# Two blocks of a fused kernel merged into one with new engine orders

### What is the reference?

```python
x = x + _L0_cond_ref(fside, cond[:, None, :], x, 5120)   # softmax, scale, top-k mask of ones
x = x + _L1_cond_ref(x, cond[:, None, :], W_emb, b_emb, g_norm, W_qkv, g_q, g_k, W_out)
x = x + _L2_cond_ref(cond, x, W_ih, W_hh, b_ih, b_hh)    # GRU over 512 steps
x = x + _L3_cond_ref(x, cond, ada_w, ada_b, qkv_w, qkv_b, out_w, out_b, ffn_w1, ffn_b1, ffn_w2, ffn_b2)

def _L0_cond_ref(emb_s, emb_t, attention_weights, k):
    adj = emb_s * emb_t * softmax(attention_weights) / sqrt(n)
    adj = adj.at[:, diag, diag].set(-inf)
    return ones at the top k entries of adj.reshape(g, n * n), zeros elsewhere

def _L1_cond_ref(x, emb, W_emb, b_emb, g_norm, W_qkv, g_q, g_k, W_out):   # 16 heads of 32
    scale, shift = split(emb @ W_emb + b_emb)
    xn = _rms_norm(x, g_norm) * (1.0 + scale) + shift
    q, k, v = split(xn @ W_qkv)
    q, k = _rms_norm(q, g_q), _rms_norm(k, g_k)
    o = softmax(q @ k.T * d ** -0.5) @ v
    return o + o @ W_out

def _L3_cond_ref(x, timestep_embed, ada_w, ada_b, ...):
    shift1, scale1, gate1, shift2, scale2, gate2 = split(timestep_embed @ ada_w + ada_b)
    ...
```

### Which lines change?

The two blocks become one, `first_phase`. Behind the search the work goes by row tiles: ties are found, ranked within each row by a scan that starts at zero, compared with what is still allowed, and added, all on VectorE; each tile is squared, scaled by ScalarE, turned into one of two banks, modulated and split, and projected, while the next tiles are still being summed. TensorE, ScalarE and VectorE each have a written-out order. Of the modulation columns those of the two gates stay ahead of the heads, 32 others are summed four at a time in the first eight heads, and their results are added behind the heads. The last value projection runs in the first head. The 40 constant turns behind the turned rows are left out, the 34 ahead of the output projection stay. q and k rows use five banks in place of six, and `raw` holds two row tiles in place of four. The classes above the function are moved and not changed, but for `Heads` and `GroupedHeads`, which now take their buffers from a room; the small constant of the row norm is now a bias in the square root.

```diff
-def topk_phase(nc, X, const, x_in, side, cond, jobs, a, mod, room, given, dit_mod, gates_dram, spare):
+def first_phase(nc, X, const, x_in, side, cond, jobs, a, mod, room, given, dit_mod, gates_dram, spare, w_qkv, w_out, pool_jobs):
...
-    BESIDE, BEFORE_TIES = 3, 8
+    V_BANK = (3, 4, 0, 5)
+    BESIDE, BEFORE_TIES = 3, 15
...
+        banks = m.ps("banks", [P, 8, D])
+        bank = [banks[:, i] for i in range(6)]
+        x_bank = [banks[:, 6 + i] for i in range(2)]
...
+        LATE, GATES = (2, 3), (4, 5)
...
+        out_of = [bank[n % 5] if n < first_v else bank[V_BANK[t]] for n, (t, j) in enumerate(projections)]
...
        @block.sync
+            def load_chunk(i):
+                j = CHUNKS[i]
                 w = a["ada_w_turned"][j] if i in ON_VECTOR else ada_w[:, :, j * D:(j + 1) * D]
                 sp.dma_start(ada[i], w).then_inc(ada_loaded[i], 16)
-                if i == 0:
-                    for n in range(split.SLOTS):
-                        split.load(sp, n)
+
+            load_chunk(0)
+            for n in range(split.SLOTS):
+                split.load(sp, n)
+            load_chunk(1)
+            for i in GATES:
+                load_chunk(i)
+            for j, g in enumerate(("L1_cond_g_q", "L1_cond_g_k")):
+                sp.dma_start(g_qk[:, j, :], a[g].rearrange("(o d) -> o d", o=1).broadcast_to([P, DH]))\
+                  .then_inc(cond_loaded, 16)
             for n in range(split.SLOTS, len(split.pieces)):
                 split.load(sp, n)
+            for i in LATE:
+                load_chunk(i)
+            sp.wait_ge(split.lo_done, len(split.pieces))
+            for j in range(pool_split.SLOTS):
+                pool_split.load(sp, j)
...
        @block.scalar
...
+            def row_squares(t):
                 act.wait_ge(x_done, t + 1)
-                act.activation(squares[:], X[:, t, :], ACT.Square, accum_out=ss[:, t:t + 1]).then_inc(squared, 1)
+                act.activation(squares, X[:, t, :], ACT.Square, accum_out=ss[:, t:t + 1]).then_inc(squared, 1)
                 act.wait_ge(squared, t + 1)
-            act.wait_ge(ms_made, 1)
-            act.activation(rstd[:], ss[:], ACT.Sqrt).then_inc(root_made, 1)
-            act.wait_ge(rstd_made, 1)
-            for t in range(TT // 2, TT):
+                act.activation(rstd[:, t:t + 1], ss[:, t:t + 1], ACT.Sqrt, scale=1.0 / D, bias=eps[:]).then_inc(root_made, 1)
+
+            def norm_rows(t):
+                act.wait_ge(rstd_made, t + 1)
                 act.activation(xn[:, t, :], X[:, t, :], ACT.Identity, scale=rstd[:, t:t + 1]).then_inc(xn_made, 1)
+
+            def modulate(t):
+                act.wait_ge(xn_turned, t + 1)
+                for k in range(KD):
+                    ins = act.activation(y32[:, t, k * P:(k + 1) * P], x_bank[t % 2][:, k * P:(k + 1) * P], ACT.Identity,
+                                         scale=mod[:, k, 0:1], bias=mod[:, KD + k, 0:1])
+                ins.then_inc(y_made, 1)
+
+            def row_high(t):
+                act.wait_ge(y_made, t + 1)
+                act.activation(yh[:, :, t * P:(t + 1) * P], y32[:, t, :].rearrange("p (k c) -> p k c", k=KD), ACT.Copy)\
+                   .then_inc(yh_made, 1)
+
+            act.wait_ge(eps_made, 1)
+            row_squares(0)
+            norm_rows(0)
             act.wait_ge(mod_made, 2)
+            modulate(0)
+            row_squares(1)
+            row_high(0)
+            norm_rows(1)
+            modulate(1)
+            row_high(1)
+            row_squares(2)
+            square(0)
+            norm_rows(2)
+            square(1)
+            modulate(2)
+            row_squares(3)
+            root(0)
+            square(2)
+            row_high(2)
+            norm_rows(3)
+            square(3)
+            modulate(3)
+            root(1)
+            row_high(3)
+            high_part(0, 0)
+            high_part(0, 1)
+            square(4)
+            square(5)
+            low_again(0, 0)
+            high_part(1, 0)
+            root(2)
+            square(6)
+            high_part(1, 1)
+            low_again(0, 1)
+            low_again(1, 0)
+            square(7)
+            high_part(2, 0)
+            high_part(2, 1)
+            root(3)
+            low_again(1, 1)
+            low_again(2, 0)
+            act.preload_act_table(ACT.Exp)
+            high_part(3, 0)
+            high_part(3, 1)
+            low_again(2, 1)
+            low_again(3, 0)
+            low_again(3, 1)
+            high_values(0)
+            high_values(1)
+            copy_q(0)
+            high_values(2)
+
...
        @block.gpsimd
...
+            hs.credits(pool)
+            pool.memset(vh[:, :, :, DH:DH + 2], 1.0).then_inc(sums_ready, 1)
+            pool.memset(vl[:, :, :, DH:DH + 2], 0.0).then_inc(sums_ready, 1)
+            pool.wait_ge(qkv_ready, len(projections))
+            pool.wait_ge(lo4_again, 2 * TT)
+            pool.wait_ge(gate_added, 2)
+            for j in range(len(pool_split.pieces)):
+                pool_split.cut(pool, j)
...
        @block.tensor
...
+            def late_column(i, f):
+                if f == 0:
+                    pe.wait_ge(ada_loaded[LATE[i]], 16)
+                for k in range(KD):
+                    mm = pe.matmul(late_bank[:, i, f:f + 1], ada[LATE[i]][:, k, f * P:(f + 1) * P], c_T[:, k, :],
+                                   start=(k == 0), stop=(k == KD - 1))
+                mm.then_inc(late_cols, 1)
+
             columns = iter([(f, k) for f in range(2 * KD) for k in range(KD)]
-                           + [(i, f, k) for i in here for f in range(KD) for k in range(KD)])
+                           + [(i, f, k) for i in GATES for f in range(KD) for k in range(KD)])
 
...
+            def turn_qk(h):
+
+                pe.wait_ge(q_copied, h + 1)
+                pe.wait_ge(k_copied, h + 1)
+                if 0 < h <= len(LATE) * KD:
+                    late_column((h - 1) // KD, (h - 1) % KD)
+                for i, src in enumerate((q4, k4)):
+                    for t in range(TT):
+                        mm = pe.transpose(q_bank[i][:, t * P:(t + 1) * P],
+                                          src[:, t, h, :, :].rearrange("p f d -> p (f d)"),
+                                          const["ident16"][:])
+                mm.then_inc(qk_turned, 1)
+
+            def prefix(t):
+                pe.wait_ge(ranked, t + 1)
+                mm = pe.matmul(pref[t], const["below"][:], ties[:, t:t + 1], start=True, stop=(t == 0))
+                for s in range(t):
+                    mm = pe.matmul(pref[t], const["ones32"][:], ties[:, s:s + 1], start=False, stop=(s == t - 1))
+                mm.then_inc(pref_ready, 1)
+
+            def turn_rows(t):
+                pe.wait_ge(xn_made, t + 1)
+                if t >= 2:
+                    pe.wait_ge(y_made, t - 1)
+                for k in range(KD):
+                    mm = pe.transpose(x_bank[t % 2][:, k * P:(k + 1) * P], xn[:, t, k * P:(k + 1) * P], const["ident"][:])
+                mm.then_inc(xn_turned, 1)
+
+            def project(n):
+                t, j = projections[n]
+                if j == 0:
+                    pe.wait_ge(yl_made, t + 1)
+                bank_of = [i % 5 for i in range(first_v)] + list(V_BANK)
+                last = max((i for i in range(min(n, first_v)) if bank_of[i] == bank_of[n]), default=None)
+                if last is not None:
+                    pe.wait_ge((normed, q_gained)[last % 2], last // 2 + 1 if last % 2 == 0 else 2 * (last // 2 + 1))
+                if n == len(projections) - 1:
+                    pe.wait_ge(gate_rows_made, 1)
+                for k in range(KD):
+                    mm = products(pe, out_of[n],
+                                  (yh[:, k, t * P:(t + 1) * P], yl[:, k, t * P:(t + 1) * P]),
+                                  (w_qkv[0][:, k, j * D:(j + 1) * D], w_qkv[1][:, k, j * D:(j + 1) * D]),
+                                  k == 0, k == KD - 1)
+                mm.then_inc(qkv_ready, 1)
+
+            prefix(0)
             beside(BEFORE_TIES)
-            pe.wait_ge(ties_counted, TT)
-            pe.matmul(pref, const["below"][:], ties[:], start=True, stop=False)
-            for s in range(1, TT):
-                mm = pe.matmul(pref[:, s:TT], const["ones32"][:], ties[:, 0:TT - s], start=False, stop=(s == TT - 1))
-            mm.then_inc(pref_ready, 1)
-            for c in columns:
-                (emb_column if len(c) == 2 else ada_column)(*c)
-            pe.wait_ge(xn_made, TT)
+            prefix(1)
+            turn_rows(0)
+            prefix(2)
+            turn_rows(1)
+            project(0)
+            prefix(3)
+            project(1)
+            beside(2 * KD * KD)
+            turn_rows(2)
+            project(2)
+            project(3)
+            turn_rows(3)
+            for n in range(4, 7):
+                project(n)
+            pe.wait_ge(gate_added, 2)
```

(229 more changed lines are left out.)

983 lines of the change are left out of this document (393 added, 590 removed).

### Where does the old version spend its time?

The page is one execution under the profiler, slowest core; times in us unless marked ns, Lnnn a source line. Parts: engine busy times, 40 slices in busy tenths (PEclk is TensorE's granted clock), DMA queues, the critical chain, the costliest instruction groups (busy, mean ns, idle before and its releaser), DMA issues.

```text
span 1790.0 us, 125144 instructions; the slowest of 8 cores (1783.9 to 1790.0 us)
## 1 busy us (share of the span) xinstructions
PE 1718.2 (96%) x53340; PEld 1573.4 (88%) x53340; DVE 1405.9 (79%) x8937; ACT 1144.5 (64%) x6523; POOL 104.9 (6%) x87
## 2 busy tenths in 40 slices
PE   3798889999999999999999999999999999999998
PEld 3665656999999999999999999999999999846667
DVE  6968963888888888888888888888777777857752
ACT  6548845667777777777776777776666666535533
POOL 1017900000000000000000000000000000030001
PEclk9999999999999999999999999999999999999999
DMA  8102200111111111111111111213600000004202
GB/s 262 51 28 54 64 14 14 48 60 48 60 54 53 60 48 59 48 59 59 48 59 48 60 53 54 59 48 61 211 1 1 1 1 1 1 24 142 95 25 83
DMA packets 62628, 99.18 MB, mean 55 GB/s; under 512 B 6120, under 2 KB 39152, under 8 KB 61808
## 3 DMA queue, kind: packets, MB, share of 16 engines
q1 hardware_dynamic: 62448, 97.38, 17.6%
HBM read 71.67 MB, written 25.69 MB: 54 GB/s over the span
## 4 chain that ended last, share of the span: by engine, by line
PE 83%; DVE 2%; ACT 1%; issue 0%; DVEq 0%
PE gru_banks L1592 35%; PE gru_banks L1603 34%; PE gru_banks L609 4%; PE gru_banks L611 4%; PE gru_banks L610 4%; PE gru_banks L1875 1%; PE gru_banks L837 1%; DVE dit_head_nmax L879 0%; DVE beside_room L2207 0%; PE gru_banks L616 0%; ACT x_room L858 0%; DVE dit_stats L2189 0%; DVE x_room L2266 0%; DVE x_room L889 0%; PE gru_banks L1343 0%
## 5 line engine op out<-in xcount | busy, mean ns | idle before, releaser
L1592 PE MATMUL gru_banks<-gru_state_parts,w_hh_room 128*128 128x32 f16 x24576 | 968.5, 177 | 2.4 <-DVE gru_state_parts L1751 1.3
L1603 PE MATMUL gru_banks<-gru_state_parts,w_hh_room 128*128 128x32 f16 x24576 | 924.2, 176 | 0.9 <-issue 0.9
L1592 PEld LDWEIGHTS gru_banks<-gru_state_parts,w_hh_room 128*128 128x128 f16 x24576 | 805.0, 96 | 4.1 <-issue 1.7
L1603 PEld LDWEIGHTS gru_banks<-gru_state_parts,w_hh_room 128*128 128x128 f16 x24576 | 796.2, 96 | 1.1 <-issue 1.1
L1673 ACT ACTIVATE gru_banks<-gru_banks 128x2 f32<-128x2 f32 x512 | 80.4, 157 | 209.4 <-DVE gru_banks L1746 209.3
L1696 ACT ACTIVATE gru_hist_room<-gru_state 128x4 f32<-128x4 f32 x512 | 107.8, 211 | 157.6 <-DVE gru_state L1751 157.6
L1751 DVE TENSOR_TENSOR_SCAN gru_state_parts<-gru_banks,gru_keep_and_old 128x6 f16<-128x6 f32 x1024 | 173.3, 169 | 39.2 <-ACT gru_banks L1691 0.7
L1746 DVE TENSOR_TENSOR_SCAN gru_banks<-gru_given_gates,gru_banks 128x6 f32<-128x6 f32 x512 | 89.4, 175 | 125.2 <-PE gru_banks L1603 125.2
L1746 DVE TENSOR_TENSOR_SCAN gru_z_in<-gru_given_gates,gru_banks 128x6 f32<-128x6 f32 x1024 | 162.0, 158 | 0.1
L1751 DVE TENSOR_TENSOR_SCAN gru_state<-gru_banks,gru_keep_and_old 128x6 f32<-128x6 f32 x1024 | 156.7, 153 | 0.0
L1688 ACT ACTIVATE gru_z_gate<-gru_z_in 128x2 f32<-128x2 f32 x512 | 104.0, 203 | 15.6 <-DVE gru_z_in L1746 0.2
(11 more groups left out here) (320 smaller groups left out, 2589.1 us busy)
## 6 DMA issues: line engine op xcount, KB each, us to landing
gru_given_w<-in_L_cond_qkv_w SPq DMA_DIRECT2D x48, 256.0 KB, 3.0
w_qk_parts<-gru_parts_w SPq DMA_DIRECT2D x32, 256.0 KB, 2.1
gru_given_w<-in_L_cond_ffn_w SPq DMA_DIRECT2D x32, 256.0 KB, 3.1
w_parts<-gru_parts_w SPq DMA_DIRECT2D x32, 256.0 KB, 2.5
beside_room<-w_qk_parts SPq DMA_DIRECT2D x16, 512.0 KB, 4.0
w_v_parts<-gru_parts_w SPq DMA_DIRECT2D x16, 256.0 KB, 2.5
gru_given_w<-in_L_cond_out_w SPq DMA_DIRECT2D x16, 256.0 KB, 3.0
w_out_parts<-gru_parts_w SPq DMA_DIRECT2D x16, 256.0 KB, 2.4
```

What stands on the lines that cost most here:

```text
L1592: mm = pe.matmul(columns[:, j, 0], w_hh[1][:, k, c:c + P], parts[:, par, 0, k, :, LAST].broadcast_to([P, COPIES]), start=opens, stop=False ...
L1603: mm = pe.matmul(columns[:, j, :, 0:COPIES // 2], w_hh[0][:, k, c:c + P], parts[:, par, :, k, :, LAST].broadcast_to([P, 2, COPIES // 2]), ...
```

### What were the times without the change?

| what | value |
| --- | --- |
| median of 3 runs | 1789.73 us (1788.96 to 1790.68) |
| profiled execution, its time / span of the slowest core | 1791.72 us / 1790.0 us |
| spans of the eight cores | 1783.9 to 1790.0 us |
| granted TensorE clock of the cores | 0.997 to 1.000 |
| PE / DVE / ACT / POOL busy | 96% / 79% / 64% / 6% |
| share of the GRU's products (L1592, L1603) in the chain that ended last | 35% and 34% |

### What was expected?

From the first projections on, TensorE was taken as the bound. First scores 8 us earlier, less 3 us charged to the heads, gave 5 us, or 1785 us; predicted 1784.5 us, between 1778.5 and 1789.5.

### Faster or slower?

The edit hardly moved the run time (+0.18%).

The changed kernel takes 1793.27 us (median of 18 runs; the kernel before 1789.79 us in the same sittings). The ratio is 1.0018, with an interval of 1.0010 to 1.0026: slower, by some 3 us. The prediction said 1784.5 us, between 1778.5 and 1789.5.

What follows compares the result with a forecast made beforehand.

Steps and rivals of the forecast that it cites:

- The first projection: Behind the found threshold: about twelve VectorE and ScalarE steps, 13 us, so projecting starts at 95 us instead of 112.6.
- The first scores: Start of the first head: at about 138 us instead of 146.20 us, 8 us earlier.
- the columns left between the projections: On TensorE, among the eight q and k projections: 32 modulation columns, put at 7 us.
- The price of a column: TensorE's time per modulation column: 0.22 us, with 64 columns counted in 13.79 us.
- the 32 late columns: Modulation columns run in eight heads: 0.22 us each, 7 us.
- the columns and the last value projection together: Work added to the heads: charged 3 us, as TensorE's slack takes perhaps two thirds.
- TensorE's slack: In the heads, TensorE busy 17.24 of 20 us beside VectorE's 19.05: takes perhaps two thirds of the added work.
- the value projection in the first head: The last value projection, run inside the first head: 2.6 us.
- Everything behind the heads only moves: From the end of the heads to the kernel's end: the work shifts in time, with no cost or gain counted.
- The strongest way to the other side: Constants gone, projections start at half speed, norm-stage waits, late columns fully paid: 10 us back, 1793 us; slower given 0.12.

### Why was the prediction wrong?

The forecast was 1784.5 us, 5 us less than before; measured were 1793.3 us, 3 us more. The kernel became slower mainly because TensorE stands still for 2.5 us in place of 1.7 us where the merged block ends. Behind that stand its clock falls to 0.50 at about 252 us on all eight cores, and on four of the eight in the trace (74 of 104 core records) to 0.81 from about 264 to 424 us. With 14 constant turns that shorten the stand to 1.8 us, 6 of 80 core records had the low clock; the runs with all cores at full clock took 1787.1 us, 2.6 us less than the kernel before (1789.7), though over all its runs (median 1788.3 us) no difference from before can be claimed. With the stand lengthened to 2.5 us in the old kernel, 34 of 80 records had the low clock where none of 144 beside it had, and with constants and a stand of 2.3 us 36 of 56.

Step by step:

- The first projection was put 13 us behind the found threshold, at 95 us. It came 15.4 us behind it on all eight cores (95.1 to 97.4 us). VectorE waits 3.2 us for the second tile's prefix, which stands in TensorE's order behind 15 columns of the scale and shift (6.54 us).
- The first scores were forecast 8 us earlier and came 9.5 us earlier. Wrong terms cancel. The start was 2.4 us too late, and the first products start 0.43 us apart in place of 0.22, for 2 to 5 us on the eight cores. Against that the columns left between the projections were put at 7 us and take 0.95 us, as only four of them were left for that place.
- The price of a column, 0.22 us, was read from a row of 64 records in 13.79 us. A column is two records (the 15 columns above are 30), so that row has 32 columns, at 0.43 us each. In the changed kernel's heads a column takes 0.24 us. That the 32 late columns were put at 7 us and take 7.6 us is luck.
- The heads were charged 3 us for the columns and the last value projection together, as two thirds were to go into TensorE's slack, and grew by 6.1 us. In 20 us of the heads before, TensorE was busy 17.24 us and VectorE 19.05, and the difference was taken for room. With the columns left out the heads are 4.0 us shorter and the cores ended 3.4 to 3.9 us sooner: a head with four columns takes 6.28 us in place of 5.83. The other 2.1 us are left with the value projection in the first head, put at 2.6 us of work.
- "Everything behind the heads only moves" is the step that failed outright: it put the seams and the clock behind the heads at nothing. The stand grew by 0.8 us, the fall to 0.50 costs 1.5 us in the gate inputs, and 0.81 another 5.4 us there and 0.6 us in the rest.
- The strongest way to the other side named the clock and a time of 1793 us, but at the wrong place: it looked for the fall where constants were taken out, ahead of the projections. There the products do start at half speed, and putting 40 constants back won 1.5 us up to the turn of q and k. The costly fall is at the far end of the block, where no line of the computation was changed. That its 1793 us are what was measured is mostly luck.

The time between products says what the row of the granted clock doesn't: on core 3 they start 0.43 us apart from 97.4 to 100.0 us and 0.22 us apart from then on, while the row reads 1.00 throughout. The Trainium skill ("TensorE: Matmul & The Clock Gate", Part 1, "Wait — 56ns, not 53.3ns?") gives 426.7 ns from start to start for 512 columns on a cold array and 215.7 ns on a warm one. By that rule the first products ran at 1.2 GHz; the trace agrees, with 0.43 and 0.22 us.

Why the stand is longer is in the traces. The kernel before cleared the semaphores of its first block at the seam of the two blocks at 110 us (0.35 us), the merged kernel does it at its end, behind the other list (0.27 us), each with a barrier of all engines behind it. With one list and one barrier the stand was still 2.2 us, as clearing the longer list takes 0.59 us.

What stays open: how a stand leads to 0.81 for 160 us on one pair of cores and not on the next. A fall to 0.50 on its own is not enough: in the changed kernel cores 0, 1, 4 and 5 fell at 251 to 255 us and kept 1.00 afterwards, and falls at 118 to 122 us and at 303 to 313 us brought no 0.81 in any trace looked at. A fall and a long stand are not needed either: one core went to 0.81 without a fall, and in the kernel with the 14 constants and 40 more ahead of the projections (a stand of 1.8 us, 12 of 48 records) one pair was at 0.81 before it came to the stand. So the stand makes the 0.81 much more frequent (44 of 640 records with 1.7 or 1.8 us, 210 of 320 with 2.2 to 2.5 us) and is not its only source.

### What carries over to other kernels?

When a change moves or merges blocks, compare TensorE's stand at every seam, and the granted clock for 200 us behind it on all cores, not only on the slowest. A seam that is taken out can leave its clearing and its barrier at the next one. A stage where TensorE shows 14% idle beside a VectorE at 95% is not free room: the fillers land ahead of something VectorE waits for, and here 4.0 of the late columns' 7.6 us and 2.1 of the projection's 2.6 us were paid. Before constants are taken out, read the distance between the first products that follow.

### What did the runs show of the hardware?

- The clock has a third state beside 1.00 and 0.50: 0.81, held for about 160 us, always on both cores of a pair (0 and 1, 2 and 3, 4 and 5, 6 and 7), also where only one of the two had fallen to 0.50 before it (cores 2 and 3 of the kernel with constants and a stand of 2.3 us). In the gate inputs, dense products of 512 columns, it takes 6.9 us on 33.7 with the fall; in the GRU, which has most of the 160 us, it takes about 0.6 us.
- The Trainium skill ("TensorE: Matmul & The Clock Gate", Part 1, "Seeing it yourself") tells of a limiter of peak current that takes a whole die to 13/16 of the clock once three cores of that die run dense matmuls. The level agrees with the 0.81 here. The extent doesn't: in the changed kernel's trace cores 2 and 3 had it and cores 0 and 1 of the same die did not, so the measurement goes for pairs.
- A difference of 0.5 us in a stand (1.8 to 2.3 us) took the share of low-clock records from 6 of 80 to 36 of 56, on two chips; on one chip 0.8 us more (1.7 to 2.5 us) took it from 0 of 144 to 34 of 80.
- GpSimd's clearing of a list of semaphores takes 0.26 to 0.59 us here, and all engines wait for it: two lists cleared in turn 0.27 and 0.35 us, the two as one list 0.59 us.
